# A routed feed-forward layer whose last 14 tiles of 256 slots become 21 half tiles of 128 slots in pairs

### What is the reference?

```python
xn = layernorm(x)                                  # 128 graphs x 128 nodes x 256
x = x + max_over_nodes(relu(adj @ xn ... + b))     # the graph layer
xf = layernorm(x).reshape(-1, 256)
probs = softmax(xf @ Wr + br)                      # 8 experts
topk_p, topk_i = top_k(probs, 2)
w = topk_p / sum(topk_p)
# tokens of one expert are gathered: expert_in (8, slots, 256)
h = gelu(expert_in[e] @ W1[e] + b1[e])             # 256 -> 1024
expert_out[e] = h @ W2[e] + b2[e]                  # 1024 -> 256
y[tok] += expert_out[e][slot] * w                  # two rows for each token
x = x + y
```

### What does the change do?

Only tiles 0 to 120 are whole. What remains is listed in units of 128 slots, 21 of them, with up to 7 experts' ends rounded up to 128 in place of 256. They run as ten pairs and a single; both halves of a pair share one pipeline step, and each half has its own expert. The products themselves keep their form; a pair's up projection has 96 matmuls of 128 columns, its down projection 48 matmuls as before. Gelu of a half, the bias add and the weight selection are done for each half. The first half's add to the output must land before the second's is issued, since a token can be in both. The list's last piece is built by a variant in half-tile units, and one block of pad records for each expert is written in place of two.

```diff
 NG = GRAPHS // GROUP
-NF = TOKENS * K // SLOTS + E - 1
+WHOLE = TOKENS * K // SLOTS - (E - 1)
+HALVES = 3 * (E - 1)
+NF = WHOLE + (HALVES + 1) // 2
+NT = WHOLE + HALVES
...
+        def places(tile):
+            if tile < WHOLE:
+                return [tile]
+            return [i for i in (2 * tile - WHOLE, 2 * tile - WHOLE + 1) if i < NT]
+        def parts_of(tile):
+            if tile < WHOLE:
+                return [(0, slice(0, SLOTS))]
+            return [(h, slice(h * P, (h + 1) * P)) for h in range(len(places(tile)))]
+        def halves_of(tile):
+            return 2 if tile < WHOLE else len(places(tile))
+        def landed(tile):
+            return 16 * sum(len(places(i)) for i in range(tile % 4, tile + 1, 4))
+        def load_experts(eng, tile):
+            return [eng.value_load(expert_t[0:1, i:i + 1], min_val=0, max_val=E - 1) for i in places(tile)]
...
# SyncE: one transposing load and one load of the record's tail for each half
+                    rows = SLOTS if tile < WHOLE else P
+                    for (h, cols), i in zip(parts_of(tile), places(tile)):
...
+                        sp.dma_start_transpose(xt[:, slot, :, cols],
+                                               src.rearrange("n t c -> (n t) c")[:, 0:2 * D]).then_inc(xt_in[slot], 16)
...
+                        sp.dma_start(meta[:, slot, h:h + rows // P], src).then_inc(meta_in[slot], 16)
...
# GpSimd
-                    for h in range(2):
+                    for h in range(halves_of(st.t - off)):
+                        if st.t - off >= WHOLE and h == 1:
+                            wait_alone(pool, added[slot], st.val(off, 2, 32, 16))
                         pool.indirect_dma_start(
...
# ScalarE
-                            act.activation(h32[:, q % 2, c % 2 * SLOTS:(c % 2 + 1) * SLOTS],
-                                           ps1[q][:, c % 2 * SLOTS:(c % 2 + 1) * SLOTS], ACT.Gelu,
-                                           bias=b1_col[:, bass.DynSlice(e * FC + c, 1)],
-                                           scale=1 / (XS * WS)).then_inc(gelu_done, 1)
+                            for h, cols in parts:
+                                cols = slice(c % 2 * SLOTS + cols.start, c % 2 * SLOTS + cols.stop)
+                                ins = act.activation(h32[:, q % 2, cols], ps1[q][:, cols], ACT.Gelu,
+                                                     bias=b1_col[:, bass.DynSlice(e[h] * FC + c, 1)],
+                                                     scale=1 / (XS * WS))
+                            ins.then_inc(gelu_done, 1)
...
# VectorE
-                    dve.scalar_tensor_tensor(res[:, slot], psy[:], 1 / (HS * WS),
-                                             b2_bc[:, bass.DynSlice(e, 1), :].broadcast_to([P, 2, D]),
-                                             ALU.mult, ALU.add).then_inc(y_read, 1)
+                    n = 2 if st.t - off < WHOLE else 1
+                    for h in range(len(e)):
+                        ins = dve.scalar_tensor_tensor(res[:, slot, h:h + n], psy[:, h:h + n], 1 / (HS * WS),
+                                                       b2_bc[:, bass.DynSlice(e[h], 1), :].broadcast_to([P, n, D]),
+                                                       ALU.mult, ALU.add)
+                    ins.then_inc(y_read, 1)
...
# TensorE, up
-                        parts = []
-                        for dc in range(DC):
-                            xh, xl = (xt[:, slot, 2 * k + dc, :] for k in range(2))
...
-                        products(ps1[c // 2][:, c % 2 * SLOTS:(c % 2 + 1) * SLOTS], parts).then_inc(h_psum, 1)
+                        for h, cols in parts_of(st.t - off):
+                            parts = []
+                            for dc in range(DC):
+                                xh, xl = (xt[:, slot, 2 * k + dc, cols] for k in range(2))
...
+                            ins = products(ps1[c // 2][:, c % 2 * SLOTS + cols.start:c % 2 * SLOTS + cols.stop], parts)
+                        ins.then_inc(h_psum, 1)
...
# TensorE, down
-                            for h in range(2):
+                            for h in range(halves):
                                 ins = pe.matmul(psy[:, h, :],
-                                                hidden[:, slot, k, c * SLOTS + h * P:c * SLOTS + (h + 1) * P], w,
...
+                                                hidden[:, slot, k, c * SLOTS + h * P:c * SLOTS + (h + 1) * P],
+                                                mats[h % len(mats)][kw],
```

More of the change, by code:

```diff
@@ L57 @@
 DEFAULT = (E - 1) * 128 + EMPTY_TILE - (E - 1) * RTILES
+HALF_BITS = 8
+HALF_DEFAULT = (E - 1) * 256 + 2 * EMPTY_TILE - (E - 1) * 2 * RTILES
 XS, WS, HS = 2.0**11, 2.0**8, 2.0**6
@@ L134, in build @@
         onesf = sb("onesf", [E, E], F32)
-        iota_i = sb("iota_i", [P, 1 + NF], I32)
+        iota_i = sb("iota_i", [P, 1 + NT], I32)
         rank = sb("rank", [P, E], F32)
         region_row = sb("region_row", [P, E], F32)
-        entry_no = sb("entry_no", [E, NF], F32)
+        entry_no = sb("entry_no", [E, NT], F32)
         entry_base = sb("entry_base", [E, 1], F32)
+        half_base = sb("half_base", [E, 1], F32)
         tok_no = sb("tok_no", [P, GROUP], F32)
@@ L158, in build @@
         ev = sb("ev", [E, 7], F32)
[L159 to L164, removed]
+        ev_a = sb("ev_a", [E, NT], F32)
+        ev_b = sb("ev_b", [E, NT], F32)
+        entries = sb("entries", [E, NT], F16)
+        entry_t = sb("entry_t", [1, NT], I32)
+        expert_t = sb("expert_t", [1, NT], I32)
+        rowtile_t = sb("rowtile_t", [1, NT], I32)
         count_t = sb("count_t", [1, E], I32)
@@ L175, in build @@
         ps_first = pss[0:E, 176:177]
-        ps_list = pss[0:1, 192:192 + NF]
+        ps_list = pss[0:1, 192:192 + NT]
         const_in = sem("const_in")
@@ L330, in body @@
                         sp.wait_ge(meta_done, st.val(off, plus=-3))
-                    q = sp.value_load(table(rowtile_t, st, off), min_val=0, max_val=EMPTY_TILE)
                     slot = st.slot(off, 4)
[L333 to L337, removed]
+                    rows = SLOTS if tile < WHOLE else P
+                    n = EMPTY_TILE * SLOTS // rows
+                    for (h, cols), i in zip(parts_of(tile), places(tile)):
+                        q = sp.value_load(rowtile_t[0:1, i:i + 1], min_val=0, max_val=n)
+                        src = records.bitcast(F16).rearrange("(n t) c -> n t c", t=rows)[bass.DynSlice(q, 1)]
+                        sp.dma_start_transpose(xt[:, slot, :, cols],
+                                               src.rearrange("n t c -> (n t) c")[:, 0:2 * D]).then_inc(xt_in[slot], 16)
+                        src = records.rearrange("(n h p) c -> n p h c", h=rows // P, p=P)[bass.DynSlice(q, 1)]
+                        src = src.rearrange("n p h c -> p (n h) c")[:, :, COL_W:ROW]
+                        sp.dma_start(meta[:, slot, h:h + rows // P], src).then_inc(meta_in[slot], 16)
                 if st.t % 2 == 0 and st.at(-4, GRAPHS):
@@ L363, in body @@
                         n = sp.value_load(count_t[0:1, e:e + 1], min_val=0, max_val=TOKENS)
-                        for h in range(2):
-                            dst = records[bass.DynSlice(n + (e * REGION + h * P), P), :]
-                            sp.dma_start(dst, pad_rec[:, h, :]).then_inc(pads_out, 16)
+                        dst = records[bass.DynSlice(n + e * REGION, P), :]
+                        sp.dma_start(dst, pad_rec[:, 0, :]).then_inc(pads_out, 16)
             steps(body)
             for k in range(2):
-                sp.wait_ge(added[k], 32 * ((NF + 1 - k) // 2))
+                sp.wait_ge(added[k], 16 * sum(halves_of(i) for i in range(k, NF, 2)))
         @block.gpsimd
@@ L519, in body @@
                 if st.at(off, NF):
-                    e = load_expert(act, st, off)
+                    parts = parts_of(st.t - off)
+                    e = load_experts(act, st.t - off)
                     par = st.slot(off, 2)
@@ L605, in _ @@
             dve.tensor_scalar(region_row[:], iota_i[:, 1:1 + E], float(REGION), None, ALU.mult)
-            dve.tensor_copy(entry_no[:], iota_i[0:E, 1:1 + NF])
+            dve.tensor_copy(entry_no[:], iota_i[0:E, 1:1 + NT])
+            dve.tensor_scalar(half_base[:], iota_i[0:E, 0:1], 256.0, -float(HALF_DEFAULT), ALU.mult, ALU.add)
             dve.tensor_scalar(entry_base[:], iota_i[0:E, 0:1], 128.0, -float(DEFAULT), ALU.mult, ALU.add)
@@ L682, in softmax, with take_places @@
                 assert link.k == SOFT
-            def places(st, off):
+            def take_places(st, off):
                 link = Chain(st, off, TOP + SOFT)
@@ L715, in route_rest, with full_tiles @@
                 assert link.k == REST
-            def full_tiles(link, up):
+            def full_tiles(link):
                 link(dve.tensor_tensor(ev_cc[:], count[0:E, :], identf[0:E, 0:E], ALU.mult))
                 link(dve.tensor_reduce(ev[:, 6:7], ev_cc[:], AX.X, ALU.add))
```

(107 more changed lines are left out.)

12 lines of the change are left out of this document (4 added, 8 removed).

### What does the profiler show before the change?

How to read it: one execution, slowest core, us unless ns; L and a number is a source line. 1 busy time by engine, 2 the same in 40 slices (tenths; PEclk the granted TensorE clock), 3 DMA queues, 4 the chain that set the end, 5 groups by cost and what they waited for, 6 DMA issues and landing times.

```text
span 1624.7 us, 49370 instructions
## 1 busy us (share of the span) xinstructions
PE 1506.2 (93%) x14183; PEld 1326.3 (82%) x14183; DVE 1062.8 (65%) x3740; ACT 977.2 (60%) x2128; POOL 870.0 (54%) x803
## 2 busy tenths in 40 slices
PE   1138999999999999999999999999999999999996
PEld 0016888888888888888888888888888888888885
DVE  5886767766666766777766766766767666444332
ACT  4446666666666666666666666666666666445552
POOL 3464555555665565555555665565555555533333
PEclk9998999999999999999999999999999999999999
DMA  9854665665565555766555665555665565733332
GB/s 297 250 154 105 112 112 110 98 114 114 113 114 112 108 105 111 114 109 116 97 111 113 111 117 114 105 112 105 114 110 112 95 108 93 132 51 51 55 55 27
DMA packets 350469, 180.98 MB, mean 111 GB/s; under 512 B 261584, under 2 KB 339856, under 8 KB 350096
## 3 DMA queue, kind: packets, MB, share of 16 engines
q1 hardware_dynamic: 288560, 90.89, 28.3%
q0 software_dynamic: 51168, 70.16, 26.2%
q10 hardware_dynamic: 10496, 16.78, 3.2%
HBM read 35.96 MB, written 89.61 MB: 77 GB/s over the span
## 4 chain that ended last, share of the span: by engine, by line
PE 91%; DVE 3%; issue 1%; DMA 1%; POOL 1%; ACT 0%; SPq 0%; POOLq 0%; DVEq 0%; ACTq 0%
PE psy L989 44%; PE ps L886 43%; PE psa L886 2%; POOL records L415 1%; PE psl L886 1%; DMA xta<-rec 1%; DVE w_all L569 1%; DMA h<-in_L_ffn_b 1%; DVE xs L586 0%; PE pss L928 0%; DVE stats L575 0%; PE pss L923 0%; DVE amax L871 0%; DVE rec L592 0%; PE pss L900 0%
## 5 line engine op out<-in xcount | busy, mean ns | idle before, releaser
L436 POOL DMA_INDIRECT out<-res,tok x270 | 464.1, 1719 | 548.6 <-DVE res L832 468.2
L886 PE MATMUL ps<-xt,w_all 128*128 128x256 f16 x6480 | 734.0, 274 | 1.3 <-ACT h L529 0.8
L989 PE MATMUL psy<-w_all,hidden 128*128 x6480 | 729.3, 273 | 1.1 <-DVE res L822 1.1
L886 PEld LDWEIGHTS ps<-xt,w_all 128*128 x6480 | 635.4, 98 | 79.2 <-issue 3.7
L989 PEld LDWEIGHTS psy<-w_all,hidden 128*128 128x128 f16 x6480 | 633.1, 98 | 75.3 <-issue 1.3
L848 DVE SCALAR_TENSOR_TENSOR hidden<-h,hidden 128x512 f16<-128x512 f32 x540 | 349.9, 690 | 417.1 <-ACT hidden L542 415.2
L529 ACT ACTIVATE h<-ps,b_col 128x256 f32<-128x256 f32 x1080 | 429.8, 474 | 235.0 <-PE ps L886 176.9
L415 POOL DMA_INDIRECT records<-rec,dest x256 | 269.5, 1053 | 155.8 <-issue 85.6
L542 ACT ACTIVATE hidden<-h 128x512 f16<-128x512 f32 x540 | 313.2, 641 | 0.0
L501 ACT ACTIVATE shift<-amax,gb_col 128x1 f32<-128x1 f32 x128 | 37.8, 295 | 210.0 <-DVE amax L871 210.0
L483 ACT ACTIVATE rec<-xs 128x256 f16<-128x256 f32 x128 | 53.4, 417 | 168.3 <-DVE xs L586 164.3
(11 more groups left out here) (117 smaller groups left out, 712.0 us busy)
## 6 DMA issues: line engine op xcount, KB each, us to landing
xin<-in_x SPq DMA_DIRECT2D x64, 256.0 KB, 3.2
out<-xin SPq DMA_DIRECT2D x128, 128.0 KB
w_all<-in_L_ffn_W ACTq DMA_DIRECT2D x14, 1024.0 KB, 6.2
out<-res,tok POOLq DMA_INDIRECT x270
records<-rec,dest POOLq DMA_INDIRECT x256
records<-pad_rec SPq DMA_DIRECT2D x18, 132.5 KB, 4.4
xt<-records SPq DMA_TRANSPOSE x135, 4.2
meta<-records SPq DMA_DIRECT2D x135, 9.0 KB, 3.1
```

The source lines that it names most:

```text
L436: pool.indirect_dma_start(out=out, out_offset=bass.IndirectOffsetOnAxis(ap=tok[:, st.slot(off, 8), h:h + 1], axis=0), in_=res[:, slot, h, ...
L886: ins = pe.matmul(psum, a, b, start=n == 0, stop=n == len(parts) - 1)
L989: ins = pe.matmul(psy[:, h, :], hidden[:, slot, k, c * SLOTS + h * P:c * SLOTS + (h + 1) * P], w, start=c == 0 and n == 0 and h == 0, stop ...
```

### How fast was the old version?

| what | value |
| --- | --- |
| median of 3 | 1625.46 us (1625.38 to 1626.73) |
| profiled execution, its own time | 1626.4 us |
| profiled execution, span | 1624.7 us, 49370 instructions |
| TensorE busy | 1506.2 us (93%) |
| VectorE, ScalarE, GpSimd busy | 65%, 60%, 54% |
| chain that ended last, by engine | PE 91%, DVE 3%, issue 1%, DMA 1%, POOL 1% |
| chain, by line | PE psy L989 44%, PE ps L886 43% |
| L436, adds to the output | x270, mean 1719 ns on GpSimd |
| granted clock of TensorE | 0.995 of full speed |

### Did it help?

New time over old: 1.0113, so slower.

The changed kernel takes 1644.04 us (1643.62 to 1644.43) where the kernel before takes 1625.42 us: a ratio of 1.0113, with an interval of 1.0095 to 1.0130. It is slower by 18.6 us, though it has 3.5 tiles less to compute. The profiled execution has a span of 1642.0 us (50261 instructions), 17.3 us over the span before.

The account below looks back on a forecast made before the run. The prediction took TensorE's matmuls as the bound after the graphs run out: 1625.5 - 36.7 + 2.4 + 2 + 1 = 1594 us, or 1595 us with some of the register cost; the range was 1590 to 1608 us.

Parts of the forecast that it names:

- Where the change acts TensorE sets the pace: After the graphs run out, TensorE alone sets 10.48 us a tile; 3.5 tiles fewer take 36.7 us off.
- Short matmuls of 128 columns at 56 to 58 ns: In the halves' up projections, against 54.6 ns in proportion, because of added weight loads: 2.4 us back in all.
- Address instructions: On TensorE's queue, 64 register instructions of 46 ns in a pair's up stage just fit; otherwise up to another 10 us.
- + 1 for the list and handovers: Term of the sum for the whole kernel: 1 us added for the list and handovers.
- The tail: At the kernel's end, the last pair's two ordered adds hold back the single half's add: about 2 us more.
- a pace of 98 ns for a weight load: Slower case: weight loads pace the short up matmuls, 43.7 us back, ending at 1635 us; slower had chance 0.07.
- ScalarE's gelus and VectorE's halves: In the pair steps, ScalarE's extra gelus and VectorE's halves fit in the period; no time was added for them.

### Why was the prediction wrong?

The forecast was 1595 us, and 1590 to 1608 us as the range; 1644.0 us was measured, slower and not faster. The main cause: in a pair the queue that feeds TensorE became the limit, because each half has its own expert and so its own weight addresses, computed by register instructions between the weight loads. With the up projection's weights at fixed addresses, which takes out these instructions and two of the four expert reads, the kernel took 1597.3 us; with the instructions alone taken out and all four reads kept it took 1604.1 us.

- Where the change acts TensorE sets the pace, 5.24 us for 48 matmuls of 256 columns, and 3.5 tiles are worth 36.7 us. This held: the whole tiles of the changed kernel keep 5.24 us a stage, and with 36.7 us taken off for them the parts that were added come out within 0.5 us of the measured difference.
- Short matmuls of 128 columns at 56 to 58 ns. This held for the array. 96 of them took 5.36 us, 55.8 ns each, in the run with fixed addresses, and also in the kernel before with its last 14 tiles split into short matmuls with one expert each (1627.4 us, 2 us over the kernel before). The Trainium skill, TensorE: Matmul & The Clock Gate, section "Wait — 56ns, not 53.3ns?", gives 55.8 ns for 128 columns, 53.3 ns of array time and a fixed 2.5 ns; these two traces agree to the digit.
- Address instructions: 64 x 46 ns = 2.9 us of a 5.4 us stage, "that just fits", at most another 10 us in all. This is the step that failed. The 46 ns is the length of the record and not what an instruction takes of the queue. In a pair's up stage 64 of them are spread over 8.3 us, 132 ns from one to the next with the loads and matmuls between them, and nowhere in this stretch do two of them start less than 124 ns apart. It makes no difference whether two weight loads start between them (1505.356 to 1505.480 us) or one (1505.480 to 1505.604 us). 64 x 132 ns is 8.4 us, and 8.57 us was the stage, 33 us more over ten pairs; taking these instructions out gave back 39.9 us (1644.0 to 1604.1 us). The trace before could have shown it: there too the closest start 124 ns apart, and 32 a stage need 4.0 us, hidden under 5.24 us of matmuls. The short matmuls from which the prediction took the pace of the queue, four of 16 columns in 0.08 us, have no address instructions among them: all 4320 that this line has in the kernel before are those of the 135 up projections, 32 each. The Trainium skill, Perfetto Trace Analysis, section "Sequencer-only Instruction (DRAIN, etc)", says that the profile records only the execution of such an instruction, from T2 to T3; fetch and decode come ahead of it and a semaphore update may follow. The 46 ns beside 124 ns agree with that.
- The expert reads weren't in the sum; "+ 1 for the list and handovers" stood for everything of that kind. Each takes about 0.64 us of the queue. A step had two and has four, 2.5 us, and the first address instruction and load come behind them. The queue ran 1.3 us ahead of TensorE at the end of a down stage, so some 1.5 us stayed open before an up stage, 13.9 us in all. With fixed addresses and all four reads kept the lead was 1.9 to 2.1 us, the gap 0.8 us, and 1604.1 us the time; with the two up reads gone the gap was zero. In whole tiles the lead was 2.1 us, more than the 1.3 us of two reads, and so nothing of them was seen before.
- The tail: about 2 us, from an estimate of 2 to 3 us for an add to land. It grew by 3.2 us. An add landed in 3.6 to 5.5 us from its start, of which 1.54 us are its issue, or 2.1 to 3.9 us from the end of the issue; either way the estimate was too low at its upper end. Second halves added to spare rows, with no wait for the first, gave 2.0 us back in the changed kernel, and 5.3 us where the up projection has fixed addresses (1597.3 to 1592.0 us). There the ordered adds end last.
- The way named for a slower result was a pace of 98 ns for a weight load, ending at 1635 us. The pace of 89 ns came near to it, but for another reason: with fixed addresses the loads had records as long (97 to 98 ns) and the pace was 55.8 ns. The length of a load's record was no bound on its rate.
- ScalarE's gelus and VectorE's halves fitted: the chain of the changed kernel passes through neither in the pair stage, up to the last pair's down projection.

What stays open: whether the 124 ns belong to the register instruction's own fetch and decode or to the load that needs its result, since every run took both away together. The trace narrows it. In the slow up stage of a pair the next weight load starts 95 to 100 ns after each of the 64 address instructions, about 50 ns after the end of its record. In the kernel before, where the array is the limit, the loads start 109 ns apart and the address instructions 124 ns apart, at changing places between the loads: they run ahead, and their pace does not wait for a load to start.

### What carries over to other kernels?

Cutting a tile to use less of the array is only worth the columns it saves if the queue that feeds the array stays ahead. Count, for one step, the register instructions and table reads on that queue, and price each by the distance between starts in the trace where they lie closest, not by the length of its record. Reads that stand together cost, in this kernel, only what exceeded the queue's lead, which is seen from the start of the first of them to the end of the stage in front. If the sum exceeds the array's time, "issue" appears in the chain, and what helps is to let several matmuls share an address, or to have fewer reads in a step.

### What did the runs show of the hardware?

- A stage of 48 matmuls of 256 columns hides 32 address instructions, and together with its neighbour two reads of 0.64 us; a stage with 96 matmuls of 128 columns takes 5.36 us with 0 or with 32 of them, and 8.57 us with 64.
- Address instructions with records of 46 ns start 124 ns apart at the closest, with one weight load between or with two.
- The queue of TensorE started a step's reads at most 2.1 us before the end of the down stage. Two reads (1.3 us) left no gap, four (2.5 us) left 0.8 us even where the stages around them were fast.
- The granted clock showed the same limit by accident. In one pair, after 1.47 us without a matmul (1487.8 to 1489.3 us) and some 1.5 us of the up stage at the full level (2.4 GHz), the clock was at half (1.2 GHz) for 3.4 us, and the short matmuls ran at 107 ns each, 15 in 1.60 us. Meanwhile the queue got ahead, and after the clock was back at 2.4 GHz, with matmuls running one behind another all the while, 15 of them ran in 0.89 us, 59 ns each, until the lead was spent and 18 took 1.63 us again, 91 ns each. The stage took 8.57 us, as long as those at the full clock. The rows are of the chain of waits of the changed kernel, in three narrow stretches:

```profile
1491.98 1.60 PE ps L956 x15
...
1494.33 0.89 PE ps L956 x15
...
1495.50 1.63 PE ps L956 x18
```
